# A key table of raw fp32 rows, fp32 transposes in two banks and fp32 weighted sums, in a windowed cross attention with FFN on eight cores

## The chip, the cores and the metric

One Trainium2 chip, all eight NeuronCores, one batch element on each; the cores exchange nothing. The time is that of the slowest core in microseconds of the device. Each core has TensorE (PE), VectorE (DVE), ScalarE (ACT), GpSimd (POOL) and SyncE (SP), a private SBUF and PSUM (8 banks of 512 fp32 columns on 128 partitions), and 16 DMA engines to HBM.

## The reference

```python
x = x + xattn(layernorm(x), ctx, seg)      # x (8, 224, 1024), ctx (8, 750, 1024)
x = x + ffn(layernorm(x))                  # binarized weight: sign(w) * mean|w| per row, and bias
def xattn(q, kv, seg):                     # 16 heads of 128, R = 64
    kv_c, q_c = kv @ W_kvc, q @ W_dq       # 256 and 384 wide
    q_nope, q_rope = q_c @ W_uq, rope(q_c @ W_qr)
    k_nope, v, k_rope = kv_c @ W_uk, kv_c @ W_uv, rope(kv_c @ W_kr)
    scores = (q_nope . k_nope + q_rope . k_rope) / sqrt(192)
    good = (k_ids <= seg) & (k_ids >= seg - 8)      # nine keys for each query
    return softmax(where(good, scores, -1e30)) @ v @ W_o
```

## The kernel before

Everything is kept transposed: features on partitions, the 224 positions as columns. The keys are absorbed: instead of k_nope the kernel multiplies the queries by W_uk, so that scores are taken against the 256 columns of kv_c.

**Precision by halves.** A matmul on operands of type fp32r goes through TensorE once; a plain fp32 matmul goes through twice, which the profile shows as two records. For fp32r the kernel splits an operand into a high half (the rounded value) and a low half (value minus high) and multiplies high x high, high x low and low x high (`three`, L981 to L984).

**Table.** For six chunks of 125 context rows TensorE forms kv_c (L1044, eight fp32 matmuls of 256 columns), turns it (L1021) and forms the rotated part (L1031). ACT copies the row whole (L468) and its high half (L473), DVE makes the low half (L765), and TensorE adds both into the mean of all rows (L1010, L1011; `mean_part`). DVE multiplies by cosine and sine (L755), POOL adds (L373). ACT's queue stores each chunk to a table in HBM: 128 rotated floats (the 64 twice), 256 high, 256 low, so TW = 640. Row 750 is the mean, for queries without a window. Between chunks DVE does the first layer norm's centring and the window and index work; `dq` (L1075) then runs on W_dq tiles of 128 x 512.

**Queries.** For eight head pairs p TensorE does qr and uq (L1110, nine fp32 matmuls), the rotation's swap (L1120) and, a pair late, the product with W_uk (`absorb`, twelve split matmuls, L982 to L984), whose halves ACT (L431) and POOL (L352) make from raw tiles. After each of pairs 1 to 6 POOL issues two indirect DMAs (`gather`, L377), each of which brings the 126 windowed keys of a tile of 14 queries into SBUF, twelve early ones (G_EARLY). POOL then waits until they have landed, makes the low rotated queries of the last pairs (L403), waits for the mask and issues four more. `rotate(7)` on DVE (L816, L818) waits for POOL's first two L403, since they read the buffer that it writes.

**Attention.** Sixteen tiles t, two to a round n. In a round TensorE's order is: turn keys of tile 2n+1 (`keys_t`: an fp32 transpose L1090 and four fp32r matmuls by the identity, L1092, into five blocks over banks 0 and 1), turn the scores of the round before (L1185), `score(2n)` (mask L1164, six products with kv_c halves L1171, `three` on the rotated part), turn the probabilities of round n-2 (L1193), keys of tile 2n+2, `score(2n+1)`, then `weighted` for the two tiles of round n-2: twelve split matmuls (L982 to L984) of gathered halves with probability halves. ACT copies turned keys (L503), scores (L555) and probabilities (L566) and takes the exponential (L545); DVE makes the low part of the rotated keys (L795), the softmax (L861 to L875), the low probabilities (L882) and the low weighted sums (L888). There is one set of key banks, so `keys_t(t)` waits for L795 of tile t-1, which on DVE stands behind the softmax. Filling matmuls (`warm`, L989, fixed counts) stand in the waits of the last two rounds.

**Value, wo, FFN.** `value` (W_uv) uses tiles that POOL split during attention, `project` and the code behind it 32 tiles of W_o, loaded as the eight slots of the raw buffer come free; SP's queue mixes in the FFN weight (eight blocks of 512 KB, both as stationary operand and, in row form, for the row norms). The row form (FFR) overwrites gathered rows: SP waits for the weighted sums of enough tiles before each block (L327). Everything is ordered by hand-written queues and semaphores.

## Time and profile before

| | before |
|---|---|
| median of 3 runs (lowest to highest) | 228.75 us (228.01 to 229.48) |
| the profiled execution: time / span of the slowest core | 228.16 / 226.3 us |
| spans of the eight cores | 219.1 to 226.3 us |
| PE / DVE / ACT / POOL busy | 202.4 / 134.9 / 114.3 / 84.1 us |
| chain that ended last | PE 52%, DVE 16%, DMA 15%, ACT 8%, issue 5% |
| DMA | 41.55 MB, mean 184 GB/s |
| a gather on POOL (L377), sixteen | 965 ns each |
| copy of turned keys on ACT (L503), 128x640, sixteen | 706 ns each |

A busy PE is one that has an instruction in the pipe; matmuls overlap, so that the start-to-start distance, not the duration, is what one costs. "Idle before" names what ended an engine's wait. The rows below are all of core 3, the slowest.

### The profile page before, as it was taken

The page shows a single profiled execution, that of the slowest core. Times are in us where ns is not written, and L with a number is a line of the kernel's source. Part 1 is how long each engine was busy: PE and PEld are TensorE (multiplying, and loading weights), DVE is VectorE, ACT ScalarE, POOL GpSimd, SP SyncE. Part 2 cuts the span into 40 slices and gives each one's busy share as a digit, 9 for nine tenths or more (in the row PEclk, how much of TensorE's full clock was granted, in tenths as well). Part 3 has the DMA queues.
Part 4 walks back from the last instruction along what each step waited for, and adds up shares of the span by engine and source line. Part 5 has one row for each costly group of instructions (what it writes and reads, how often), then busy time and mean ns, then how long its engine had stood idle before and what let it go on. Part 6 is the DMA issues. An engine that isn't in the chain of part 4 may idle for free.

```text
span 226.3 us, 3858 instructions; the slowest of 8 cores (219.1 to 226.3 us)
## 1 busy us (share of the span) xinstructions
PE 202.4 (89%) x1368; PEld 188.7 (83%) x1368; DVE 134.9 (60%) x302; ACT 114.3 (50%) x239; POOL 84.1 (37%) x86
## 2 busy tenths in 40 slices
PE   0789999999799998878999997899998996899993
PEld 0568888999799998778899987799988895899993
DVE  0001688542887769557778877456223859917585
ACT  0221315611664757657777764267489645502460
POOL 9801211105555664499920000024243657301312
PEclk9999999999999999999999999999999999699999
DMA  5999942567889889260333436065999999000004
GB/s 125 261 301 344 337 170 92 152 197 190 277 243 305 279 294 337 78 205 0 97 94 104 177 93 188 0 148 171 283 306 320 304 323 370 8 4 0 3 7 155
DMA packets 20617, 41.55 MB, mean 184 GB/s; under 512 B 2456, under 2 KB 8327, under 8 KB 20598
## 3 DMA queue, kind: packets, MB, share of 16 engines
q1 hardware_dynamic: 16746, 33.23, 46.7%
q0 software_dynamic: 1280, 5.24, 7.5%
q10 hardware_dynamic: 2572, 2.83, 4.3%
q8 instruction: 11, 0.18, 0.3%
q14 instruction: 8, 0.07, 0.1%
HBM read 38.46 MB, written 2.84 MB: 182 GB/s over the span
## 4 chain that ended last, share of the span: by engine, by line
PE 52%; DVE 16%; DMA 15%; ACT 8%; issue 5%; POOL 1%; SPq 1%; ACTq 0%; POOLq 0%
PE ps L1110 8%; PE ps L1044 6%; DMA w_raw<-in_wo 6%; PE ps L982 5%; DMA split_f<-in_ctx 5%; PE ps L1247 4%; PE ps L984 4%; PE ps L983 4%; PE ps L1075 4%; DMA w_raw<-in_uk 4%; DVE probs_t L882 2%; PE ps L1171 2%; PE ps L1288 2%; PE ps L1248 2%; ACT probs_t L566 2%
## 5 line engine op out<-in xcount | busy, mean ns | idle before, releaser
L352 POOL TENSOR_TENSOR w_low<-w_raw,w_high 128x512 fp32r<-128x512 f32 x32 | 42.9, 1342 | 78.5 <-ACT w_high L431 77.9
L1247 PE MATMUL ps<-heads_split,w_high 128*128 128x448 f32 x128 | 42.8, 389 | 3.7 <-DVE w_low L634 2.8
L431 ACT ACTIVATE w_high<-w_raw 128x512 fp32r<-128x512 f32 x40 | 24.9, 628 | 20.2 <-DMA w_raw<-in_wo 11.9
L1248 PE MATMUL ps<-heads_split,w_low 128*128 128x224 f32 x128 | 34.6, 270 | 0.0
L1044 PE MATMUL ps<-split_f 128*125 128x256 f32 x96 | 26.5, 417 | 7.9 <-DMA split_f<-in_ctx 7.9
L1247 PEld LDWEIGHTS ps<-heads_split,w_high 128*128 128x128 f32 x128 | 24.8, 194 | 7.2 <-DVE w_low L634 3.0
L1110 PE MATMUL ps<-parts,w_raw 128*128 128x224 f32 x144 | 28.6, 353 | 0.0
L1044 PEld LDWEIGHTS ps<-split_f 128*125 128x125 f32 x96 | 18.4, 205 | 11.3 <-DMA split_f<-in_ctx 8.9
L1110 PEld LDWEIGHTS ps<-parts,w_raw 128*128 128x128 f32 x144 | 26.6, 190 | 0.1
L1248 PEld LDWEIGHTS ps<-heads_split,w_low 128*128 128x128 f32 x128 | 25.3, 198 | 0.0
L634 DVE TENSOR_TENSOR w_low<-w_raw,w_high 128x512 fp32r<-128x512 f32 x16 | 13.2, 830 | 16.3 <-ACT w_high L431 16.0
L377 POOL DMA_INDIRECT gathered_split<-key_table,idx x16 | 15.4, 965 | 3.6 <-issue 3.1
L1288 PE MATMUL ps<-gathered_split,split 128*128 128x224 f32 x128 | 15.1, 277 | 0.3 <-POOL gathered_split L413 0.2
L1288 PEld LDWEIGHTS ps<-gathered_split,split 128*128 128x128 f32 x128 | 14.6, 192 | 0.6 <-POOL gathered_split L413 0.4
L1171 PE MATMUL ps<-split,parts_split 128*128 128x224 f32 x96 | 14.7, 288 | 0.0
L373 POOL TENSOR_TENSOR gathered<-parts 125x64 f32<-125x64 f32 x12 | 3.6, 319 | 28.1 <-DVE parts L755 28.1
L503 ACT ACTIVATE parts_split<-ps 128x640 fp32r<-128x640 f32 x16 | 11.3, 706 | 4.7 <-PE ps L1092 4.2
L765 DVE TENSOR_TENSOR gathered_split<-ps,gathered_split 125x256 fp32r<-125x256 f32 x6 | 2.5, 424 | 17.9 <-ACT gathered_split L473 17.9
L1171 PEld LDWEIGHTS ps<-split,parts_split 128*128 128x128 f32 x96 | 12.1, 192 | 0.2
L982 PE MATMUL ps<-probs_t,gathered_split 128*128 128x224 f32 x32 | 9.6, 299 | 2.5 <-DVE probs_t L882 2.3
L888 DVE TENSOR_TENSOR split<-ps,split 128x448 fp32r<-128x448 f32 x16 | 9.7, 620 | 2.8 <-ACT split L571 2.5
L571 ACT ACTIVATE split<-ps 128x448 fp32r<-128x448 f32 x16 | 8.6, 545 | 3.8 <-PE ps L984 2.5
(163 smaller groups left out, 468.6 us busy)
## 6 DMA issues: line engine op xcount, KB each, us to landing
w_raw<-in_wo SPq DMA_DIRECT2D x32, 256.0 KB
gathered<-in_ffn SPq DMA_DIRECT2D x8, 512.0 KB, 3.5
split_f<-in_ff SPq DMA_DIRECT2D x8, 512.0 KB, 6.8
w_raw<-in_uq SPq DMA_DIRECT2D x16, 192.0 KB
split_f<-in_ctx SPq DMA_DIRECT2D x5, 500.0 KB, 13.0
w_raw<-in_uk SPq DMA_DIRECT2D x8, 256.0 KB
w_raw<-in_uv SPq DMA_DIRECT2D x8, 256.0 KB
w_raw<-in_dq SPq DMA_DIRECT2D x6, 256.0 KB
```

The lines of the kernel that those rows point to most:

```text
L352: pool.tensor_tensor(WLO[:, u % NW, 0:WIDTH[u]], WRAW[:, u % NW, 0:WIDTH[u]], WHI[:, u % NW, 0:WIDTH[u]].bitcast(f32), ALU.subtract).then_ ...
L377: pool.indirect_dma_start(out=G[:, t, :].bitcast(f32), out_offset=None, in_=table, in_offset=bass.IndirectOffsetOnAxis(ap=IDX[:, t:t + 1], ...
L431: act.activation(WHI[:, u % NW, 0:WIDTH[u]], WRAW[:, u % NW, 0:WIDTH[u]], ACT.Copy).then_inc(S["w_hi_act"], 1)
L503: act.activation(KT[:, t % KTR, 0:1 + 2 * KV, :], TURNED_KEYS, ACT.Copy).then_inc(S["kt_hi"], 1)
L634: dve.tensor_tensor(WLO[:, u % NW, 0:WIDTH[u]], WRAW[:, u % NW, 0:WIDTH[u]], WHI[:, u % NW, 0:WIDTH[u]].bitcast(f32), ALU.subtract).then_i ...
L982: pe.matmul(out_, whi, xhi, start=first, stop=False)
L1044: last = pe.matmul(PS[0:CK, 6 + e, 0:KVC], CTX[:, c, CK * k:CK * (k + 1)], KVW[:, k, :], start=(k == 0), stop=(k == KD - 1))
L1110: last = pe.matmul(dst, raw_tile(u, k), QCF[:, k, :], start=(k == 0), stop=(k == KC - 1))
L1171: pe.matmul(dst, KT[:, t % KTR, (K_LO if zk else K_HI) + w - 1, :], queries, start=False, stop=False)
L1247: pe.matmul(out_, whi, x2, start=first, stop=False)
L1248: return pe.matmul(out_[:, 0:N], wlo, x2[:, 0:N], start=False, stop=final)
L1288: return pe.matmul(psn(ff_bank[m]), w, Y[:, k, z, :], start=(k == 0 and z == 0), stop=(k == KD - 1 and z == 1))
```

## The change

The table holds the row itself, 128 rotated floats and 256 of kv_c in fp32 (TW = 384), all six chunks in SBUF and one store for each. The low half of a row and the mean matmuls of each chunk go; POOL sums the chunks and one fp32 matmul forms the mean. A tile of keys is turned by three fp32 transposes into bank 0 or 1 by parity, ACT copies the high halves of all 384 columns and DVE makes all low halves (before, only the rotated part needed one after turning); keys are turned one tile further ahead, and the ring of key buffers grows from 3 to 4. The probabilities are copied whole, and a weighted sum is one fp32 matmul for each 128 columns. Fourteen gathers are early instead of twelve, the seventh pair of them before the last `uk` split. The row-form FFN blocks are loaded in the order 7, 6, 0 to 5, the first two ahead of any weighted sum, block 5 only when all sixteen tiles are done.

```diff
-HI, LO = 2 * R, 2 * R + KVC
-TW = LO + KVC
+TW = 2 * R + KVC
+GATH_N = 10240
-KTR = 3
+KTR = 4
-G_EARLY = 2 * (PAIRS - 2)
+G_EARLY = 2 * (PAIRS - 1)
...
+        def turned_keys(t):
+            return PS[:, t % 2, 0:KW].rearrange("p (w n) -> p w n", n=128)
...
                 if u == FFR_FROM:
-                    for m in range(KD):
-                        sp.wait_ge(S["pv_mm"], -(-(m + 1) * D // TW))
-                        sp.dma_start(FFR[:, m, :], ffn[:, D * m:D * (m + 1)]).then_inc(ff_dma[m], 16)
+                    sp.wait_ge(S["mask_ready"], 1)
+                    for m in (KD - 1, KD - 2, *range(KD - 2)):
+                        if m < KD - 2:
+                            tiles = min(NT, -(-(m + 1) * D // TW))
+                            sp.wait_ge(S["pv_mm"], tiles)
+                        sp.dma_start(FFR[m], ffn[:, D * m:D * (m + 1)]).then_inc(ff_dma[m], 16)
...
             for c in range(NC):
                 e = c % 2
+                if c:
+                    pool.wait_ge(S["row_full"], c + 1)
+                    if c > 1:
+                        pool.wait_ge(S["mean_sum"], c - 1)
+                    pool.tensor_tensor(ROW_SUM[0:CK, :], ROW[0:CK, 0, :] if c == 1 else ROW_SUM[0:CK, :], ROW[0:CK, c, :],
+                                       ALU.add).then_inc(S["mean_sum"], 1)
...
-                if 0 < p < PAIRS - 1:
+                if p:
                     gather(2 * p - 2)
                     gather(2 * p - 1)
                 split(at("uk", p))
...
-                act.dma_start(table[CK * c:CK * (c + 1), HI:TW], ROW[0:CK, c % NR, :].bitcast(f32)).then_inc(row_dma[c % NR], 16)
-                act.dma_start(table[CK * c:CK * (c + 1), 0:HI], ROPE[0:CK, c % NR, :]).then_inc(row_dma[c % NR], 16)
+                act.dma_start(table[CK * c:CK * (c + 1), :], ROWS[0:CK, c, :]).then_inc(row_dma, 16)
...
-                act.activation(ROW_F[0:CK, :], PS[0:CK, 6 + e, 0:KVC], ACT.Copy).then_inc(S["row_full"], 1)
...
-                act.activation(ROW[0:CK, c % NR, 0:KVC], PS[0:CK, 6 + e, 0:KVC], ACT.Copy).then_inc(S["row_hi"], 1)
+                act.activation(ROW[0:CK, c, :], PS[0:CK, 6 + e, 0:KVC], ACT.Copy).then_inc(S["row_full"], 1)
...
-                act.activation(KT[:, t % KTR, 0:1 + 2 * KV, :], TURNED_KEYS, ACT.Copy).then_inc(S["kt_hi"], 1)
+                act.activation(KT[:, t % KTR, 0, :, :], turned_keys(t), ACT.Copy).then_inc(S["kt_hi"], 1)
...
-                dve.wait_ge(S["row_hi"], c + 1)
-                dve.tensor_tensor(ROW[0:CK, c % NR, KVC:2 * KVC], PS[0:CK, 6 + e, 0:KVC], ROW[0:CK, c % NR, 0:KVC].bitcast(f32),
-                                  ALU.subtract).then_inc(S["row_lo"], 1)
...
-                dve.tensor_tensor(KT[:, t % KTR, K_ROPE_LO, :], PS[:, 0, 0:128], KT[:, t % KTR, K_ROPE, :].bitcast(f32),
+                dve.tensor_tensor(KT[:, t % KTR, 1, :, :], turned_keys(t), KT[:, t % KTR, 0, :, :].bitcast(f32),
                                   ALU.subtract).then_inc(S["kt_lo"], 1)
...
+                if p == PAIRS:
+                    keys_low(0)
                 for h in range(2 if p else 0):
                     if h and p == PAIRS - 1:
                         rotate(p)
-                        keys_low(0)
...
-            def probs_low(n):
...
-            def mean_part(c):
...
+            def mean_row():
+
+                pe.wait_ge(S["mean_sum"], NC - 1)
+                pe.matmul(PS[0:1, 1, 0:KVC], ONES[0:CK, 0:1], ROW_SUM[0:CK, :], start=True, stop=True).then_inc(S["mean_mm"], 1)
...
                 pe.wait_ge(g_dma[t], 16)
-                if t:
-                    pe.wait_ge(S["kt_lo"], t)
-                pe.transpose(PS[:, 0, 0:128], G[:, t, 0:HI].bitcast(f32), IDENT)
-                for w in range(2 * KV):
-                    last = pe.matmul(TURNED_KEYS[:, 1 + w, :], G[:, t, HI + 128 * w:HI + 128 * (w + 1)], IDENT_R[:, :], start=True, stop=True)
+                if t >= 2:
+                    pe.wait_ge(S["kt_lo"], t - 1)
+                for w in range(1 + KV):
+                    last = pe.transpose(turned_keys(t)[:, w, :], G[:, t, 128 * w:128 * (w + 1)], IDENT)
...
                 for d in range(KV):
-                    vhi, vlo = (G[:, t, o + 128 * d:o + 128 * (d + 1)] for o in (HI, LO))
-                    phi, plo = (PT[:, t % PTR, z, :, :, :].rearrange("p h g q -> p (h g q)") for z in range(2))
-                    last = three(psn(pv_bank(t), d), vhi, vlo, phi, plo, True, True)
+                    last = pe.matmul(psn(pv_bank(t), d), G[:, t, 2 * R + 128 * d:2 * R + 128 * (d + 1)],
+                                     PT[:, t % PTR, :, :, :].rearrange("p h g q -> p (h g q)"), start=True, stop=True)
...
             for n in range(NB):
-                keys_t(BT * n + 1)
+                if n < NB - 1:
+                    keys_t(BT * n + 2)
                 if n:
                     turn(n - 1)
                 score(BT * n)
                 if n >= LAG:
                     probs_t(n - LAG)
                 if n < NB - 1:
-                    keys_t(BT * n + 2)
+                    keys_t(BT * n + 3)
```

GpSimd at the end of the query stage, before: the last `uk` splits (L352), the low rotated queries (L403) and the gathers (L377).

```order
L377 DMA gathered_split<-key_table,idx 128x640 x2
L352 TENSOR_TENSOR w_low<-w_raw,w_high 128x512
L377 DMA gathered_split<-key_table,idx 128x640 x2
L352 TENSOR_TENSOR w_low<-w_raw,w_high 128x512 x2
L403 TENSOR_TENSOR heads_split<-tmp,heads_split 64x32x7 x3
L377 DMA gathered_split<-key_table,idx 128x640 x4
L349 CAST w_high<-w_raw 128x512
```

The same place in the changed program (L380 is the gather, L405 the low rotated queries).

```order
L380 DMA gathered<-key_table,idx 128x384 x2
L352 TENSOR_TENSOR w_low<-w_raw,w_high 128x512
L380 DMA gathered<-key_table,idx 128x384 x2
L352 TENSOR_TENSOR w_low<-w_raw,w_high 128x512
L405 TENSOR_TENSOR heads_split<-tmp,heads_split 64x32x7 x3
L380 DMA gathered<-key_table,idx 128x384 x2
L349 CAST w_high<-w_raw 128x512
```

Two gathers have moved between the last two splits, ahead of the low rotated queries and of the wait for all early gathers that stands there.

TensorE in one round of attention after the change, from one pair of weighted sums (L1175) to the next; L1064 turns keys, L1158 scores and L1166 probabilities.

```order
L1175 MATMUL ps<-probs_t,gathered 128x224 x4
L1064 MATMUL ps<-consts,gathered 128x128 x3
L1158 MATMUL ps<-consts,parts 112x128 x2
L1137 MATMUL ps<-query_onehot,mask 128x224
L1144 MATMUL ps<-split,parts_split 128x224 x6
L961 MATMUL ps<-heads_split,parts_split 128x224
L962 MATMUL ps<-heads_split,parts_split 128x224
L963 MATMUL ps<-heads_split,parts_split 128x224
L1166 MATMUL ps<-consts,parts 128x112 x2
L1064 MATMUL ps<-consts,gathered 128x128 x3
```

The ten instructions that turn two tiles of keys (1 + 4 for each) are now six, and the twelve behind them for the weighted sums of two tiles are four; the rest stands as before.

## Rows read from the trace of the kernel before

**Rows 1.** Windows: busy us by engine (instructions), granted clock, DMA share, GB/s.

```profile
100.00:145.00 45.00, 40.36 (x342) 38.12 (x342) 33.34 (x80) 29.98 (x65) 13.90 (x15) 1.00 0.32 100
145.00:158.00 13.00, 12.74 (x104) 12.70 (x105) 7.42 (x19) 8.29 (x22) 3.87 (x3) 1.00 0.47 127
158.00:190.00 32.00, 31.02 (x193) 28.52 (x192) 16.11 (x19) 21.32 (x39) 14.46 (x11) 1.00 0.98 314
```

**Rows 2.** The chain that ended last: start us, us, what.

```profile
22.49 0.48 PE ps L1044 x2
23.20 1.30 PE ps L1044 x6
```

**Rows 3.** Timeline: start us, us, engine, line, operation, xcount, [idle before <-releaser].

```profile
32.11 0.36 DVE L755 TENSOR_TENSOR parts<-ps,consts 125x64 f32<-125x64 f32 x2
...
33.28 0.42 DVE L765 TENSOR_TENSOR gathered_split<-ps,gathered_split 125x256 fp32r<-125x256 f32 x1 [0.82 <-ACT gathered_split L473]
...
37.09 0.36 DVE L755 TENSOR_TENSOR parts<-ps,consts 125x64 f32<-125x64 f32 x2
...
37.50 1.40 PE L1075 MATMUL ps<-gathered,w_raw 128*128 128x224 f32 x6 [0.37 <-DVE parts L755]
```

**Rows 4.** Timeline of ACT, its wait for a weight tile.

```profile
56.25 0.63 ACT L431 ACTIVATE w_high<-w_raw 128x512 fp32r<-128x512 f32 x1 [4.03 <-DMA w_raw<-in_uk]
```

**Rows 5.** Key table: gathers' landing times; timeline of POOL and DVE.

```profile
DMA to landing us min/median/max: 4.0/5.2/6.5
...
83.83 2.51 POOL L352 TENSOR_TENSOR w_low<-w_raw,w_high 128x512 fp32r<-128x512 f32 x2 [1.66 <-ACT w_high L431]
...
88.45 1.36 POOL L403 TENSOR_TENSOR heads_split<-tmp,heads_split 64x224 fp32r<-64x224 f32 x2 [2.12 <-ACT heads_split L509]
...
89.96 0.38 DVE L816 TENSOR_TENSOR tmp<-ps,consts 128x224 f32<-128x224 f32 x1
```

**Rows 6.** Timeline of PE, first scores to first weighted sums.

```profile
95.66 0.27 PE L984 MATMUL ps<-heads_split,parts_split 128*128 128x224 f32 x1
...
101.08 0.30 PE L1090 MATMUL ps<-consts,gathered_split 128*128 128x128 f32 x1 [1.18 <-DVE parts_split L795]
...
105.00 0.37 PE L982 MATMUL ps<-probs_t,gathered_split 128*128 128x224 f32 x1
```

**Rows 7.** Timeline of PE, one round; chain, a head pair's fp32 matmuls.

```profile
127.90 0.37 PE L982 MATMUL ps<-probs_t,gathered_split 128*128 128x224 f32 x1
...
129.44 0.30 PE L1090 MATMUL ps<-consts,gathered_split 128*128 128x128 f32 x1
...
129.98 0.39 PE L1185 MATMUL ps<-consts,parts 128*112 128x128 f32 x2
...
133.35 0.37 PE L982 MATMUL ps<-probs_t,gathered_split 128*128 128x224 f32 x1 [0.56 <-DVE probs_t L882]
...
48.23 3.42 PE ps L1110 x18
```

**Rows 8.** DVE groups by form (busy us, mean ns); L875 (ns min/median/max).

```profile
L842 DVE TENSOR_TENSOR split<-ps,split 128x448 fp32r<-128x448 f32 x16 | 9.2, 616 | 0.0
...
L882 DVE TENSOR_TENSOR probs_t<-ps,probs_t 64x224 fp32r<-64x224 f32 x16 | 6.2, 390 | 4.1 <-ACT probs_t L566 3.9
...
L795 DVE TENSOR_TENSOR parts_split<-ps,parts_split 128x128 fp32r<-128x128 f32 x16 | 4.6, 290 | 7.3 <-ACT parts_split L503 5.5 <-issue 1.6
...
L875 DVE TENSOR_TENSOR parts<-parts,stat x8: 424/425/1039, 99.7 to 139.1; 112x256 f32<-112x256 f32 x8
```

**Rows 9.** Timeline of PE at the end of attention.

```profile
142.28 0.37 PE L982 MATMUL ps<-probs_t,gathered_split 128*128 128x224 f32 x1 [0.59 <-DVE probs_t L882]
...
145.26 0.35 PE L982 MATMUL ps<-split,w_high 128*128 128x224 f32 x1 [0.31 <-DVE split L888]
```

**Rows 10.** Windows of 1 us, four such, after PE idled from 191 to 193.

```profile
193.00:194.00 1.00, 0.80 (x3) 0.77 (x4) 1.00 (x3) 0.97 (x3) 0.66 (x1) 0.63 0.00 0
...
196.00:197.00 1.00, 1.00 (x6) 0.90 (x6) 1.00 (x3) 0.00 (x0) 0.00 (x0) 0.66 0.00 0
```

More of the change, by code:

```diff
@@ L197, in program @@
         o += 4 * N
-        FFR = GF[:, 0:KD * D].rearrange("p (b n) -> p b n", b=KD)
+        FFR = [GF[:, D * m:D * (m + 1)] if m < KD - 2 else GF[:, GATH_N - D * (KD - m):GATH_N - D * (KD - m - 1)] for m in range(KD)]
         PRE = GF[:, o:o + PW]
         PEN = [GF[0:QG, o + PW + NGRP * WIN * i:o + PW + NGRP * WIN * (i + 1)].rearrange("p (g j) -> p g j", j=WIN) for i in range(3)]
-        assert G_EARLY * TW <= o
-        assert o + PW + 3 * NGRP * WIN <= NT * TW and PAIRS // 2 * TW <= o
+        assert NT * TW <= (KD - 2) * D and o + PW + 3 * NGRP * WIN <= GATH_N
         QC_N, NOPE_N, RSP_N = KC * N, 8 * N, 4 * N
@@ L259, in program @@
         g_dma = [sem(f"g_dma{i}") for i in range(NT)]
-        row_dma = [sem(f"row_dma{i}") for i in range(NR)]
+        row_dma = sem("row_dma")
         ff_dma = [sem(f"ff_dma{i}") for i in range(FF_LOADS)]
@@ L382, in _ @@
                 if p == 1:
-                    for i in range(NR):
-                        pool.wait_ge(row_dma[i], 32 * (1 + (NC - 1 - i) // NR))
-                    pool.wait_ge(mean_dma, 32)
+                    pool.wait_ge(row_dma, 16 * NC)
+                    pool.wait_ge(mean_dma, 16)
                     pool.wait_ge(S["idx_ready"], 1)
@@ L783, in query_scale @@
                 dve.tensor_tensor(QCF[:, m, :], psn(qc_bank[m]), RSTD[:, :], ALU.mult).then_inc(S["qc_f"], 1)
-            query_scale(0)
-            dve.wait_ge(S["mean_hi"], 1)
-            dve.scalar_tensor_tensor(out=MEAN[:, KVC:2 * KVC], in0=PS[0:1, 1, 0:KVC], scalar=1.0 / LK, in1=MEAN[:, 0:KVC].bitcast(f32),
-                                     op0=ALU.mult, op1=ALU.subtract).then_inc(S["mean_lo"], 1)
-            for m in range(1, KC):
+            for m in range(KC):
                 query_scale(m)
@@ L875, in softmax_norm @@
                 dve.tensor_tensor(sm, sm, sums[:, :, None].to_broadcast([ROWS_S, BT * GPT, KG]), ALU.mult).then_inc(S["sm_norm"], 1)
-            def probs_low(n):
-                dve.wait_ge(S["pt_hi"], n + 1)
-                for g in range(GPT):
-                    half = slice(KG * g, KG * (g + 1))
-                    high, low = (PT[half, BT * n % PTR:BT * n % PTR + BT, z, :, g, :] for z in range(2))
-                    ins = dve.tensor_tensor(low, PS[half, 5, 0:BT * ROWS_S].rearrange("p (i h q) -> p i h q", i=BT, q=QG), high.bitcast(f32),
-                                            ALU.subtract)
-                ins.then_inc(S["pt_lo"], 1)
             def sums_low(t):
@@ L1148, in _ @@
                     keys_t(0)
+                    keys_t(1)
                 if p:
@@ L1170, in score @@
                         queries = QL[:, zq, w - 1, GPT * t:GPT * (t + 1), :, :].rearrange("p g h q -> p (g h q)")
-                        pe.matmul(dst, KT[:, t % KTR, (K_LO if zk else K_HI) + w - 1, :], queries, start=False, stop=False)
+                        pe.matmul(dst, KT[:, t % KTR, zk, w, :], queries, start=False, stop=False)
                 if t == 0:
@@ L1175, in score @@
                 rotated = [QR[:, z, GPT * t:GPT * (t + 1), :, :].rearrange("p g h q -> p (g h q)") for z in range(2)]
-                last = three(dst, KT[:, t % KTR, K_ROPE, :], KT[:, t % KTR, K_ROPE_LO, :], *rotated, False, True)
+                last = three(dst, KT[:, t % KTR, 0, 0, :], KT[:, t % KTR, 1, 0, :], *rotated, False, True)
                 last.then_inc(S["s_mm"], 1)
```

101 lines of the change are left out of this document (41 added, 60 removed).

## The prediction

> **What bounds the kernel now.** I read the windows by stage first. In attention (100 to 145 us) TensorE is busy 40.4 of 45 us at full clock and DMA 0.32 of the time; in 145 to 158 DMA moves 127 GB/s, and in 158 to 190 it is at 0.98 and 314 GB/s [rows 1]. So attention is a matter of instructions and waits, and the stage behind it one of bytes. Those bytes are asked for only as the value projections free their weight slots, so an earlier end of attention moves the whole rest of the kernel forward. That is my main lever, and what hangs in the way of it is the place where attention starts. The chain, the timelines and the groups by form then give the terms. All are taken from one execution of 228.16 us (span 226.3); the median of the runs is 228.75, 0.6 above, and I take each term off the median.
>
> **Table and dq stage.** Between the last matmul of one context chunk and the first of the next the chain has 23.20 - (22.49 + 0.48) = 0.23 us: the two mean matmuls [rows 2]. Five of these leave ahead of dq. One stop of TensorE changes with them: the first dq matmul starts at 37.50, released by VectorE's L755 at 37.09, and that stands behind mask and index work which begins when the low half of chunk 4 (L765) ends, at 33.28 + 0.42 = 33.70 [rows 3]. With L765 gone this work starts behind the previous L755 (32.11 + 0.36), itself three mean parts (0.7) earlier, at about 31.8; it keeps its 37.09 - 33.70 = 3.4 us and L755 comes at 35.2, or when its PE input is there, about 35.4. The dq matmuls then start near 35.85, 1.65 earlier. The new mean matmul is fp32 over 256 columns: two passes of 1.30/6 = 0.22 [rows 2] against 0.23 for the pair it replaces, 0.2 more. GpSimd's five row sums, one for each chunk, hide beside its sixteen passes (3.5). **Term 1: -1.45** (bounds -1.0, if VectorE is slowed by the sums, to -1.7).
>
> **Bytes from 50 to 98 us.** A gather moves 384 instead of 640 floats a row. ScalarE waited 4.03 us for uk tile 1 [rows 4]. A part of that wait belongs to gathers issued beside it: 0.4 of two gathers of 128 x 2560 bytes is 0.26 MB, at the 314 GB/s of [rows 1] 0.8 us. I take **term 2: -0.3** (0 to -1.4, as uk tiles 6 and 7 could also come earlier), since most of the wait is latency.
>
> **Start of attention.** Here the change puts a new wait. Gathers 12 and 13 are now issued between the low halves of uk tiles 6 and 7, and GpSimd then waits for all 14 before it does the low rotated queries (L403), for which VectorE's last rotation (L816) waits. Times below are in coordinates of before, that is, without terms 1 and 2. GpSimd starts tile 6 at 83.83, about 0.7 earlier with fewer bytes, takes 2.51/2 = 1.25, issues two gathers (1.2 each): the second starts near 85.8. It lands 4.0 to 6.5 us later, median 5.2 [rows 5]; the data queues are full of uv loads then, so 91.1. Two L403 take 1.36, so L816 starts at 92.5 and not 89.96 [rows 5]. Queued behind it on VectorE are the rest of the rotation, one low query half, the keys of tile 0, two more query halves, the last low rotation and the keys of tile 1. With 0.616 for a query half of 448 columns and 0.290 for 128 columns [rows 8], 384 columns are 0.55; with 0.8 for the rotation (L816's 0.38 twice) and 0.4 for the low rotation, of as many columns, the queue is 4.1 long and ends at 96.6. TensorE needs the keys of tile 1 for the second score, which ends near 98.05 rather than 95.66 + 0.27 = 95.93 [rows 6]: +2.1. TensorE idles some 4 us before it, and the one stretch of before where it idled for long was followed by four windows of 1 us with clocks of 0.63 down to 0.50 and back to 0.66, 1.7 us of work lost [rows 10]; half of this is hidden by VectorE's queue: +0.7. From there to the first weighted sum before took 105.00 - 95.93 = 9.07, with a stop of 1.18 for the keys behind VectorE's softmax [rows 6]. The keys are now turned a tile ahead in two banks, so only the waits for the first two score copies are left: 7.6, that is -1.45. **Term 3: +1.35** (-2.0 if the gather lands before 88.4, +2.7 if it lands at 6.5 on a cold clock).
>
> **Rounds.** From weighted sum to weighted sum a round is 133.35 - 127.90 = 5.45 us late on, with 0.56 of it a wait for the low probabilities [rows 7]. TensorE's list: five key turns take 129.98 - 129.44 = 0.54 and become three at the pace of the transposes behind them (about 0.115 each), 0.35, twice a round: -0.38. Twelve split matmuls (129.44 - 127.90 less the wait for the first, 1.44) become four fp32 ones of two passes at 3.42/18 = 0.19, 1.52: +0.08. So 5.16 of work becomes 4.85, and the low probabilities (L882, twice 0.390 [rows 8], and the wait) vanish. VectorE's loop is then two key halves (1.10), maximum and subtract of 256 columns (0.87, at L875's 0.425 each), the exponential on ScalarE (0.5), sum, reciprocal and product (1.1) and two low sums of 448 columns (1.23): 4.8 too. I take 4.95. While GpSimd splits uv weights the product L875 takes 1.04 instead of 0.42 [rows 8], so the first two rounds become 5.45 and 5.3; they were 6.05 and 5.95. **Term 4: 0.6 + 0.65 + 3 x 0.5 = -2.75** (0, if VectorE's loop gets gaps, to -4).
>
> **End of attention.** Before, the last weighted sums start at 142.28 behind low probabilities, 8.93 behind those of the last round, and the value stage starts at 145.26 [rows 9]. Both low steps (0.8 each) leave the chain; the sixteen filling matmuls, whose number is fixed, hold 0.4 of it. **Term 5: -1.2** (-0.5 to -1.7).
>
> Further on: two of eight weight blocks for the row norms are now loaded before all others and the last two only behind tiles 14 and 16, where they met 13 at most. Cost taken as 0: DMA stands nearly still at the end of attention and runs at 127 GB/s behind it [rows 1]; without this cover it is the second rival. ScalarE's copies get shorter and are waited for nowhere in the new rounds.
>
> Sum: -1.45 - 0.3 + 1.35 - 2.75 - 1.2 = -4.35. **228.75 - 4.35 = 224.4 us** (0.52).
>
> **Rivals.** (a) The gather costs nothing: it lands early, or VectorE's queue is not what the score waits for. For it: 88.45 was free of such waits in the same loaded stretch. Against: the median of landings. The second score then ends 0.6 earlier than before, and the clock holds: 3.4 less, **221.0** (0.23). (b) The gain is given back to DMA: two blocks of 0.52 MB fall into the stage that runs at 314 GB/s [rows 1], 3.3 us: **227.7** (0.18). For it: that stage is full to the end. Against: it is not full until 158. (c) **Slower.** The clock falls in the rounds. Each round has six fp32 transposes where eight of ten turns were ordinary matmuls, and fewer waits elsewhere. A fall costs 1.7 as in [rows 10]; one in each of eight rounds gives 13.6, **238**; it decides from four falls on (224.4 + 6.8 = 231.2). Against it: windows of 100 to 145 us, which hold fp32 transposes of scores and probabilities, are at 1.00 [rows 1]. Chance 0.05. The Trainium skill, TensorE: Matmul & The Clock Gate, Part 4 (PE-mode transpose), says that transposes do not count as busy TensorE and the full clock does not engage in them; by it alone the time would be that of (c), by the rows it is the forecast. The 0.02 left is for a plain slowing elsewhere.
>
> **Numbers.** The range holds the forecast, most of (a) and (b), and the bounds of terms 2 to 4: (a) with 1.2 more from term 2 is 219.8, (b) with 0.5 for a later landing 228.2. Faster or slower counts from 1%, 2.3 us, which is what a measurement can tell: below 226.5 lie (a), nearly all of the forecast and a little of (b), 0.78; within, the most of (b), 0.16; above 231.0, (c), 0.06.
>
> **What will show it.** Two low rotations of GpSimd that start more than 4 us behind the last early gather, and TensorE idle ahead of the second key pair (else term 3 falls, and (a) holds). Rounds of 4.9 to 5.1 with TensorE not waiting for keys or probabilities; a round still near 5.45 means VectorE's loop is the bound. A first dq matmul near 35.9. A value stage 4 to 5 us earlier, with the wo stage as long as before; if it is longer, (b). A granted clock below 1.00 between 100 and 140 us would be (c). The forecast is wrong altogether if VectorE's key halves take far more than 0.55.

## The result, and the profile after

The changed kernel takes **222.12 us** (median of four runs, 221.35 to 222.82) and the kernel before 229.12 beside it (four runs): a ratio of 0.971, 95% interval 0.965 to 0.977. Forecast were 224.4 and a ratio of 224.4 / 228.75 = 0.981. So the sign and the range held, and the size was too small by 2.3 us. A second job on another chip gave 0.964 (0.959 to 0.970). Now and then an execution of any of these kernels runs in a slower state with a lower granted clock on some cores; the ratios leave such executions out, the medians hold them.

| | before | after |
|---|---|---|
| profiled execution: time / span of the slowest core | 228.16 / 226.3 us | 221.73 / 219.9 us |
| PE / DVE / ACT / POOL busy | 202.4 / 134.9 / 114.3 / 84.1 us | 197.5 / 131.1 / 108.7 / 87.4 us |
| DMA moved | 41.55 MB | 38.68 MB |

The windows by stage of the changed kernel answer to [rows 1]; the first three cover the start of attention, the second lying inside the first. The columns are the window, its length, busy time of PE, PEld, DVE, ACT and POOL with instructions, granted clock, DMA share and GB/s.

```profile
85.00:95.00 10.00, 5.59 (x41) 4.82 (x40) 6.94 (x17) 5.52 (x12) 3.84 (x6) 0.96 0.75 251
92.00:95.00 3.00, 2.76 (x18) 2.35 (x18) 2.48 (x6) 0.49 (x1) 2.44 (x3) 0.85 0.76 286
95.00:100.00 5.00, 4.75 (x32) 4.42 (x31) 1.87 (x4) 1.80 (x5) 4.75 (x7) 0.75 0.24 77
100.00:140.00 40.00, 38.89 (x303) 37.77 (x303) 29.47 (x65) 26.74 (x66) 10.35 (x11) 1.00 0.25 76
140.00:153.00 13.00, 13.00 (x106) 12.89 (x106) 7.99 (x19) 8.94 (x23) 4.22 (x4) 1.00 0.63 176
153.00:185.00 32.00, 29.67 (x185) 27.32 (x184) 17.20 (x19) 21.45 (x38) 15.06 (x12) 1.00 0.99 316
```

Attention (100 to 140) still stands at full clock, with TensorE busy 97% of it where it was 90%. In the stage behind it DMA is at 0.63 and not 0.47; the last FFN block, issued at 137.6 in this execution and landed 3.6 us later, now reaches into it. Ahead of attention there are ten microseconds in which TensorE is busy for only 5.6, and five behind them at a clock of 0.75.

The cores do different waits at the start of a run: the first rotated product of the context comes anywhere from 15.2 to 20.8 us, whatever the kernel. So I compare stretches, each as the median over the eight cores of one profiled execution, and only then the whole. "Queries to second score" runs from the first query matmul to the start of the second score's last one.

| us | before | after | forecast change | measured change |
|---|---|---|---|---|
| first rotated product to dq | 19.91 | 18.41 | -1.65 | -1.50 |
| dq to queries | 10.56 | 10.94 | +0.2 | +0.38 |
| queries to second score | 46.86 | 50.36 | +2.5 | +3.50 |
| to first weighted sums | 9.33 | 8.01 | -1.45 | -1.32 |
| five rounds | 28.38 | 23.40 | -2.75 | -4.98 |
| last round's sums to value stage | 11.92 | 10.72 | -1.2 | -1.20 |
| value stage | 11.50 | 11.50 | 0 | 0.00 |
| wo stage | 43.63 | 43.38 | 0 | -0.25 |
| the rest | 22.92 | 23.22 | 0 | +0.30 |

(+2.5 is the 2.1 and 0.7 of term 3, less term 2.) The column of changes adds up to -5.1 us, less than the 7.0 between the two medians. In the job on the second chip the median core of a run went from 222.4 to 215.8 us, 6.6 less, and the slowest from 224.6 to 217.8, and the profile of that job (experiment 1) has stretches that add up to -7.0 against the same column of before: its way to the second score is 49.46 us, 0.9 less than in the table, and its wo stage 42.44, 0.94 less. So a single execution says where time goes within about 1 us in these two stretches, and to some hundredths in the rounds.

**The start of attention** has the new wait. POOL's timeline:

```profile
82.86 0.95 POOL L380 DMA_INDIRECT gathered<-key_table,idx  x1 [0.27 <-DMA gathered<-key_table,idx]
83.82 1.30 POOL L352 TENSOR_TENSOR w_low<-w_raw,w_high 128x512 fp32r<-128x512 f32 x1
88.81 1.35 POOL L405 TENSOR_TENSOR heads_split<-tmp,heads_split 64x224 fp32r<-64x224 f32 x2 [3.69 <-DMA gathered<-key_table,idx]
```

GpSimd has its split done at 85.12 and stands for 3.69 us until the last early gather lands, 5.9 us after its issue at 82.86. Before it stood 2.12 us at this place, for ScalarE [rows 5]. VectorE and then TensorE stand behind it:

```profile
90.19 0.39 DVE L805 TENSOR_TENSOR tmp<-ps,consts 128x224 f32<-128x224 f32 x1 [2.20 <-POOL heads_split L405]
...
91.46 0.55 DVE L784 TENSOR_TENSOR parts_split<-ps,parts_split 128x384 fp32r<-128x384 f32 x1
```

```profile
92.15 0.52 PE L1064 MATMUL ps<-consts,gathered 128*128 128x128 f32 x3 [2.98 <-DVE parts_split L784]
```

TensorE had nothing to do for 2.98 us; the granted clock behind it is 0.85 from 92 to 95 us and 0.75 from 95 to 100, that is, a part of the time at the lower level of 1.2 GHz.

**A round** on TensorE, here the fifth and last, from one pair of weighted sums to the next, answers to [rows 7]. Left out are the rows of the rotated part's three products:

```profile
124.04 1.68 PE L1175 MATMUL ps<-probs_t,gathered 128*128 128x224 f32 x8
125.56 0.38 PE L1158 MATMUL ps<-consts,parts 128*112 128x128 f32 x2
125.78 0.26 PE L1137 MATMUL ps<-query_onehot,mask 128*128 128x224 bf16 x1
125.81 0.91 PE L1144 MATMUL ps<-split,parts_split 128*128 128x224 f32 x6
...
126.90 0.36 PE L1166 MATMUL ps<-consts,parts 112*128 112x112 f32 x2
127.09 0.26 PE L1137 MATMUL ps<-query_onehot,mask 128*128 128x224 bf16 x1
127.12 0.91 PE L1144 MATMUL ps<-split,parts_split 128*128 128x224 f32 x6
...
128.20 1.68 PE L1175 MATMUL ps<-probs_t,gathered 128*128 128x224 f32 x8
```

Nowhere in it is a bracket with a releaser. Eight passes of weighted sums take 125.56 - 124.04 = 1.52, as costed. Rounds are 4.81 us long and the last one 128.20 - 124.04 = 4.16, as no tile of keys is left to turn in it.

### The profile page after: what moved, and what is told of

Its sections match the earlier page's. It is cut to its first block, busy times and chain, and to the rows that moved or that the text cites. A ratio compares the mean times of both kernels' runs of the same rounds, so it can differ in the third digit from the quotient of the medians.

```text
span 219.9 us, 3668 instructions; the slowest of 8 cores (215.1 to 219.9 us)
## 1 busy us (share of the span) xinstructions
PE 197.5 (90%) x1294; PEld 186.1 (85%) x1294; DVE 131.1 (60%) x279; ACT 108.7 (49%) x232; POOL 87.4 (40%) x91
## 2 busy tenths in 40 slices
DMA packets 19579, 38.68 MB, mean 176 GB/s; under 512 B 2425, under 2 KB 8296, under 8 KB 19560
## 4 chain that ended last, share of the span: by engine, by line
PE 60%; DMA 18%; DVE 10%; ACT 4%; issue 4%; POOL 3%; POOLq 0%; ACTq 0%
PE ps L1019 9%; PE ps L1082 6%; DMA w_raw<-in_wo 6%; PE ps L1220 6%; PE ps L1175 6%; PE ps L1144 5%; DMA gathered<-key_table,idx 5%; PE ps L1048 4%; PE ps L961 3%; DMA w_raw<-in_uk 3%; DMA split_f<-in_kvc 3%; PE ps L963 3%; PE ps L962 3%; PE ps L1221 3%; PE ps L1261 2%
## 5 line engine op out<-in xcount | busy, mean ns | idle before, releaser
L352 POOL TENSOR_TENSOR w_low<-w_raw,w_high 128x512 fp32r<-128x512 f32 x32 | 42.0, 1312 | 75.9 <-ACT w_high L433 75.3
L1019 PE MATMUL ps<-split_f 128*125 128x256 f32 x96 | 25.3, 410 | 7.9 <-DMA split_f<-in_kvc 7.9
L380 POOL DMA_INDIRECT gathered<-key_table,idx x16 | 15.7, 983 | 3.5 <-issue 2.2
L1144 PE MATMUL ps<-split,parts_split 128*128 128x224 f32 x96 | 15.4, 297 | 0.0
L751 DVE TENSOR_TENSOR parts<-ps,consts 125x64 f32<-125x64 f32 x12 | 2.1, 219 | 22.1 <-DMA consts<-in_cst 18.1
L1175 PE MATMUL ps<-probs_t,gathered 128*128 128x224 f32 x64 | 13.6, 356 | 0.3 <-ACT probs_t L561 0.3
L376 POOL TENSOR_TENSOR gathered<-parts 125x64 f32<-125x64 f32 x12 | 5.0, 433 | 21.5 <-DVE parts L751 21.5
L1144 PEld LDWEIGHTS ps<-split,parts_split 128*128 128x128 f32 x96 | 12.7, 200 | 0.3
L1175 PEld LDWEIGHTS ps<-probs_t,gathered 128*128 128x128 f32 x64 | 11.5, 190 | 0.6 <-ACT probs_t L561 0.6
L1064 PE MATMUL ps<-consts,gathered 128*128 128x128 f32 x48 | 8.4, 290 | 3.1 <-DVE parts_split L784 3.0
```

The source lines that it names most:

```text
L352: pool.tensor_tensor(WLO[:, u % NW, 0:WIDTH[u]], WRAW[:, u % NW, 0:WIDTH[u]], WHI[:, u % NW, 0:WIDTH[u]].bitcast(f32), ALU.subtract).then_ ...
L380: pool.indirect_dma_start(out=G[:, t, :], out_offset=None, in_=table, in_offset=bass.IndirectOffsetOnAxis(ap=IDX[:, t:t + 1], axis=0)).the ...
L1019: last = pe.matmul(PS[0:CK, 6 + e, 0:KVC], CTX[:, c, CK * k:CK * (k + 1)], KVW[:, k, :], start=(k == 0), stop=(k == KD - 1))
L1144: pe.matmul(dst, KT[:, t % KTR, zk, w, :], queries, start=False, stop=False)
L1175: last = pe.matmul(psn(pv_bank(t), d), G[:, t, 2 * R + 128 * d:2 * R + 128 * (d + 1)], PT[:, t % PTR, :, :, :].rearrange("p h g q -> p (h ...
```

## The experiments

Each was run beside the kernel before. Differences are in the stretches of the table above, and "five rounds" are always those of the table. Diffs are cut to what matters; "..." marks what is left out.

**1. The change once more, on the chip of the next three.**

> The changed kernel once more, as the yardstick for the three beside it. Both theories: ratio to before near 0.971; rounds of attention of 4.8 us on every core, 23.4 us from the first weighted sum to that of the last round, GpSimd waiting 3 to 4 us for the early gathers ahead of its low rotated queries.

Measured: 219.55 us against 227.65, ratio 0.964 (0.959 to 0.970). The rounds are again 4.81 and 4.16, the stretch to the second score 49.46.

**2. The seventh pair of gathers behind the wait again.**

```diff
-G_EARLY = 2 * (PAIRS - 1)
+G_EARLY = 2 * (PAIRS - 2)
...
-                if p:
+                if 0 < p < PAIRS - 1:
                     gather(2 * p - 2)
```

> The changed kernel with twelve early gathers instead of fourteen; 12 to 15 come behind the low rotated queries, as before the change. Theory (the wait for gather 13 holds the first scores): GpSimd's wait of 3.4 to 3.7 us shrinks below 1, the second score ends 2.5 to 3.5 us earlier, the granted clock stays at 1.00 there, and the time falls by 2.5 to 3.5 us against the changed kernel, to a ratio near 0.958 to before. Rival (VectorE's queue or the weights' DMA hold the start anyway, or the later stage of bytes takes the gain back): within 0.7 us of the changed kernel.

Measured: **217.04 us**, ratio 0.954 (0.947 to 0.961), 2.5 us below the change (the median of the four holds one of 242.52; without it it is 216.34, 3.2 below). The stretch to the second score is 46.64, 3.7 less than in the changed kernel's profile and 2.8 less than in experiment 1. What follows it is within 0.1 of the table (8.11, 23.40, 10.72). A later run of the same kernel gave 0.955 (0.949 to 0.960), with 47.80 to the second score, so the pair costs 1.7 to 3.7 there by these four profiles. GpSimd was expected to wait less than 1 us; it still stands 2.6 to 2.9 us at this place on all eight cores, but for ScalarE, as in the kernel before, and its low rotations start 2.2 to 2.9 us earlier, counted from the first query matmul, than in the two profiles of the change. So the two early gathers are a loss within a gain: they give nothing back later, since tiles 12 and 13 are needed only in the last rounds.

**3. One bank for turned keys, turned in the order of before; the rest of the change stays.**

```diff
-            return PS[:, t % 2, 0:KW].rearrange("p (w n) -> p w n", n=128)
+            return PS[:, 0, 0:KW].rearrange("p (w n) -> p w n", n=128)
...
-                if t >= 2:
-                    pe.wait_ge(S["kt_lo"], t - 1)
+                if t:
+                    pe.wait_ge(S["kt_lo"], t)
...
-                if n < NB - 1:
-                    keys_t(BT * n + 2)
+                keys_t(BT * n + 1)
...
```

ScalarE's and VectorE's queues and the second turn of a round are put back in the same way.

> The changed kernel, but keys are turned into one bank and no further ahead than before the change (the wait for the keys of the tile before stays). Three fp32 transposes, fp32 sums and unsplit probabilities remain. Theory (the second bank and the look-ahead take the waits for keys out of the rounds): rounds return to 5.2 to 5.6 us late and more early on, 3 to 5 us in all are lost. Rival (the shorter list of TensorE alone makes the rounds shorter): rounds stay at 4.8 to 4.9 and the time within 1 us of the changed kernel.

Measured: 224.76 us, ratio 0.989 (0.984 to 0.994): 5.2 us above the change in the same job. The five rounds take 25.67 and not 23.40, the way to the first sums 8.68 and not 7.88 (experiment 1's). The first round takes 5.58, the next three 5.02 and the last 4.69, where 5.2 to 5.6 had been expected late on. PE's timeline has the key wait back:

```profile
113.11 1.68 PE L1169 MATMUL ps<-probs_t,gathered 128*128 128x224 f32 x8
115.73 0.52 PE L1059 MATMUL ps<-consts,gathered 128*128 128x128 f32 x3 [0.94 <-DVE parts_split L781]
```

In the stretches 3.1 us are seen (2.27 and 0.80). The median core of a run has 219.9 against 215.8, 4.1 more, and the slowest core 222.9 against 217.8; what lies between the 3.1 and these was not traced to a stretch. The two banks, with the order that they allow, carry 2.27 of the 4.98 gained in the rounds. The other 2.71 belong to the rest of the change; experiment 4 finds 1.42 of it for the sums and probabilities alone.

**4. Only the weighted sums in fp32, in the kernel before.** The low half of the values is left out (the sums take the high halves), and with it the low probabilities.

```diff
-            def probs_low(n):
...
-                    last = three(psn(pv_bank(t), d), vhi, vlo, phi, plo, True, True)
+                    last = pe.matmul(psn(pv_bank(t), d), G[:, t, HI + 128 * d:HI + 128 * (d + 1)].bitcast(f32),
+                                     PT[:, t % PTR, :, :, :].rearrange("p h g q -> p (h g q)"), start=True, stop=True)
```

> The kernel before with one part of the change: weighted sums as fp32 matmuls with unsplit probabilities, without the low probabilities on VectorE. It leaves the low half of the gathered values out of the sums (the table still holds halves), so its time, not its output, is what counts. Theory: TensorE's list gets 0.08 us longer a round, the wait for low probabilities goes (0.2 to 0.5 a round), and 0.8 twice leaves the end of attention: late rounds 5.25, 28.4 us of rounds become 26.5 to 27.5, the end of attention 10.5 instead of 11.9, 2.5 to 3 us in all, ratio 0.988. Rival (the wait only moves to the keys, which stand behind the softmax on VectorE): rounds as before, gain 1.3 or less.

Measured: 225.75 us, ratio 0.997 (0.991 to 1.003), not told from no change; the 0.988 that was expected lies outside. Stretches: five rounds 26.96 (-1.42), last sums to value stage 10.72 (-1.20, all of term 5). The first two rounds stay long (5.92 and 5.94) and the late ones shrink to 5.20 and 4.68. So term 5 belongs to this part of the change alone, and within it to the low probabilities, since the sums in fp32 are 0.08 longer for a pair of tiles (1.52 against 1.44). The 2.6 us of the stretches do not show in the whole; the wo stage was 0.4 longer and the way to the second score 0.8 in this profile, neither of which this edit touches. That these hid the gain in the whole is likely, and not shown.

**5. More work for VectorE in each round.**

```diff
                 dve.wait_ge(S["kt_hi"], t + 1)
+                if t % BT and t > 1:
+                    spare = TMP[:, :, :].rearrange("p b n -> p (b n)")[:, 0:KW].rearrange("p (w n) -> p w n", n=128)
+                    dve.tensor_tensor(spare, turned_keys(t), KT[:, t % KTR, 0, :, :].bitcast(f32), ALU.subtract)
```

> The changed kernel with one more VectorE subtract of 128x384 in each round of attention, into a scratch buffer, ahead of the low key half of the second tile (0.55 us of VectorE by the prediction's estimate). Theory: with the change a round is TensorE's own list, 4.81 us, and VectorE has slack, also while GpSimd splits; the five rounds from the first pair of weighted sums to the sixth stay at 23.4 in all and the value stage begins where it does in the changed kernel, within 0.3. Rival (the prediction's step): VectorE's loop is as long as TensorE's, about 4.8; then each round becomes 5.3, the five rounds 26, and the value stage comes 2.5 later.

Measured: rounds 4.81, the last 4.44, five 23.68; 221.67 us in one run. The theory held, the rival fell. Only the last round, whose TensorE list is 4.16, got longer, by 0.28: the slack of VectorE has an end. VectorE's timeline of one round, the added row being L786:

```profile
112.75 0.55 DVE L786 TENSOR_TENSOR tmp<-ps,parts_split 128x384 f32<-128x384 f32 x1
113.22 0.55 DVE L787 TENSOR_TENSOR parts_split<-ps,parts_split 128x384 fp32r<-128x384 f32 x1
113.69 1.15 DVE L873 TENSOR_TENSOR split<-ps,split 128x448 fp32r<-128x448 f32 x2
114.75 0.55 DVE L787 TENSOR_TENSOR parts_split<-ps,parts_split 128x384 fp32r<-128x384 f32 x1
115.21 0.42 DVE L855 TENSOR_REDUCE stat<-ps 112x4 f32<-112x256 f32 x1
115.66 0.42 DVE L857 TENSOR_TENSOR parts<-ps,stat 112x256 f32<-112x256 f32 x1
116.57 0.42 DVE L865 TENSOR_REDUCE stat<-parts 112x4 f32<-112x256 f32 x1 [0.48 <-ACT parts L540]
117.02 0.18 DVE L867 RECIPROCAL stat<-stat 112x4 f32<-112x4 f32 x1
117.24 0.42 DVE L869 TENSOR_TENSOR parts<-parts,stat 112x256 f32<-112x256 f32 x1
117.58 0.55 DVE L786 TENSOR_TENSOR tmp<-ps,parts_split 128x384 f32<-128x384 f32 x1
```

Read by starts, an instruction of 0.55 costs 0.47 (113.22 - 112.75) and the pair of 448 columns 1.06 for 1.15. This is not so where the next one reads the result: L857 starts 0.45 behind L855, which is 0.42 long. The loop with the added 0.47 is 117.58 - 112.75 = 4.83, so without it it is 4.36 at most, against TensorE's 4.81.

**6. More work for TensorE in each round.**

```diff
                         weighted(t)
+                    warm(4, s_bank(n - 1))
```

> The changed kernel with four filling matmuls (128 columns, 0.11 us each) behind the weighted sums of each round from the third on. Theory: TensorE's list binds, so each of the rounds becomes 4.81 + 0.44 = 5.25, the five rounds 25.6, the value stage comes 2.6 later. Rival: another engine's loop or the latency of the softmax holds a round, and TensorE's list is only as long by chance; then the rounds stay below 4.95 and the five below 24.2.

Measured: rounds 5.23, the last 4.57, five 25.49: +0.42 for each, where 0.44 were put in. TensorE's own list is what a round is. The value stage comes later by 2.3 (stretches). The time of the one run is 221.74, in the range of the changed kernel (218.70 to 222.82 over two chips), so this too is read from the stretches alone.

**7. TensorE kept busy in the stall.**

```diff
                 if p < PAIRS:
                     swap(p)
+                else:
+                    warm(24, 4)
```

> The changed kernel with 24 filling matmuls (2.6 us) behind the last products with W_uk, in the stretch where TensorE idles some 3 us for the first keys' low half. The wait itself stays. Theory: the clock does not fall behind it (1.00 instead of 0.75 in the windows that follow), and the time from the second score to the first weighted sums, with the second score itself, gets about 0.7 us shorter, the prediction's price for a cold clock; the value stage 0.7 to 1.2 earlier. Rival: the queue of VectorE hides the slower matmuls and nothing changes (0 to 0.2).

Measured: 219.87 us in one run; to the second score 48.89, against 50.36 and 49.46 in the two profiles of the change. PE's timeline and the windows of this kernel:

```profile
92.94 2.80 PE L968 MATMUL ps<-ident_r 128*128 128x128 f32 x24
95.58 0.51 PE L1064 MATMUL ps<-consts,gathered 128*128 128x128 f32 x3
```

```profile
95.00:100.00 5.00, 4.49 (x36) 3.89 (x35) 3.44 (x7) 1.96 (x5) 3.92 (x5) 1.00 0.92 321
```

The wait is as long as before: the first score begins 45.83 us behind the first query matmul, 45.5 to 46.2 in the seven profiles with the stall. From there to the second score's last product it takes 3.06 (difference of the medians), in those seven 3.9 to 4.3 (median 4.14). So of the stall's price **1.1 us is the clock**, and the rival (hidden by VectorE) fell; 0.7 had been taken. The changed kernel's windows of the same place are the first ones shown above, at 0.85 and 0.75.

**8. Only one of GpSimd's five row sums.** The mean row then lacks four chunks.

```diff
-                if c:
+                if c == NC - 1:
                     pool.wait_ge(S["row_full"], c + 1)
...
```

> The changed kernel with only the last of GpSimd's five row sums (leaves out chunks 1 to 4 from the mean row). Theory: the sums slow the VectorE products beside them (0.72 instead of 0.30 us for one), which is why the dq stage began 1.50 and not 1.65 us earlier; without them the way from the first rotated product to dq is 0.15 to 0.4 shorter than the changed kernel's 18.41, and nothing changes behind it. Rival: the sums run beside work that is not on the path, and it stays at 18.4 within 0.1.

Measured: 18.32 and not 18.41 from the first rotated product to dq; 220.27 us in one run. The rival held: the sums cost 0.1 on the path. The theory had seen something real, though: the VectorE instruction L719 took 0.72 us beside a sum in the changed kernel, and the same one 0.30 here. It was only not what dq waited for.

**9. The eight FFN blocks in the order 0 to 7.**

```diff
-                    for m in (KD - 1, KD - 2, *range(KD - 2)):
+                    for m in range(KD):
```

> The changed kernel with the eight row-form FFN blocks in the order 0 to 7, so that blocks 5, 6 and 7 (1.57 MB) all wait for the weighted sums of tile 16. Theory: DMA is idle before the end of attention and has room behind it, so the order costs nothing: value and wo stages (11.5 and 42.6 us) as in the changed kernel within 0.5. Rival (the prediction's second): the bytes that move behind the end of attention come out of a full DMA at 314 GB/s, 1.05 MB more are 3.3 us on the wo stage.

Measured: 225.56 us in one run, the profiled one. The value stage takes 14.33 (12.5 to 16.7 on the eight cores) where the changed kernel has 11.50 on nearly all; the wo stage, 42.2, is like that of the other kernels with the change (41.97 to 43.38). The theory fell by 2.8 us, the size of the rival, though a stage earlier than the rival put it. ACT's and PE's timelines:

```profile
147.27 0.63 ACT L433 ACTIVATE w_high<-w_raw 128x512 fp32r<-128x512 f32 x1 [3.25 <-DMA w_raw<-in_wo]
```

```profile
148.71 0.35 PE L961 MATMUL ps<-split,w_high 128*128 128x224 f32 x1 [2.26 <-DVE heads_split L894]
```

The first W_o tile, issued behind three blocks, took 6.45 us in the chain of waits. ScalarE's queue is in order: its split of that tile stands ahead of the copies of the value stage, and so three blocks at the wrong place stop TensorE, 2.26 us in this row. The tile waits for the bytes that were issued just ahead of it: DMA is at 0.96 and 268 GB/s from 140 to 145 us, and 1.57 MB at that rate are 5.9 us. But it is not the stage that runs at 314 GB/s that gets longer, as the rival had it, since DMA falls to 0.28 behind the stop:

```profile
140.00:145.00 5.00, 5.00 (x44) 5.00 (x43) 2.35 (x6) 2.15 (x6) 0.00 (x0) 1.00 0.96 268
150.00:155.00 5.00, 5.00 (x33) 4.99 (x33) 3.05 (x8) 2.97 (x9) 1.98 (x2) 0.74 0.28 91
```

A second part of the price is the clock, 0.74 in this window. On cores 2, 4, 6 and 7 the granted clock fell behind the stop (1.78 to 3.33 us), 1.7 us of full clock lost on each, and their value stages take 15.0 to 16.7 us. On the other four (stops of 0.81 to 1.95) it stayed at 1.00, and the stages take 12.5 to 13.6. The median of 14.33 lies between the two groups.

**10. Three edits together:** experiment 2, twelve filling matmuls in the rest of the stall, and seven instead of sixteen in the last round.

```diff
-            warm(16, 0)
+            warm(7, 0)
             probs_t(NB - 1)
```

> The changed kernel with three edits: the seventh pair of gathers behind GpSimd's wait again (twelve early ones), 12 filling matmuls (1.3 us) behind the last products with W_uk, and 7 instead of 16 filling matmuls between the sums of round 6 and the last turn of probabilities. Theory: GpSimd's wait goes (3.5 us less to the second score, as in the run that did this alone), a clock that falls in the 1.6 us that are left idle is kept up (0 to 0.3 more), and the last turned probabilities, which stood ready 1.1 us before the sixteen matmuls had run out, come 0.9 to 1.0 earlier: from the last round's sums to the value stage 9.8 instead of 10.72. In all 4.5 below the changed kernel: 216.3 to 217.5 where the changed kernel has 221 to 222. Rival: with fewer filling matmuls the clock falls or the VectorE chain behind is the bound, and the stage stays at 10.7; then 217 to 218.

> The changed kernel with the seventh pair of gathers behind GpSimd's wait again, once more, beside the kernel that also has the filling matmuls changed: 0.95 of the kernel before, as in its first run; the kernel with the three edits should be 0.9 to 1.2 us below it if both of the other edits are worth what the theory says, and at most 0.3 below if they are worth nothing.

Measured, five rounds each: 217.41 us, ratio **0.951** (0.944 to 0.958), and 217.37, ratio 0.955 (0.949 to 0.960), for the kernel of experiment 2. A difference of 0.9 to 1.2 had been expected, and the medians show none. The fixed filling was on the path: in the changed kernel the last probabilities are turned as soon as it runs out,

```profile
132.61 2.06 PE L968 MATMUL ps<-ident_r 128*128 128x128 f32 x16
134.51 0.38 PE L1166 MATMUL ps<-consts,parts 112*128 112x112 f32 x2
```

though VectorE had them ready at 133.06 + 0.43 = 133.49,

```profile
133.06 0.43 DVE L866 TENSOR_TENSOR parts<-parts,stat 112x256 f32<-112x256 f32 x1
```

and with seven the stretch from the last sums to the value stage is 9.78 and not 10.72 on the median core. The median core of a run is 211.8 us against 213.2, but the slowest core has the same 215.5: in the time of the kernel this 0.9 us is not resolved. The clock filling behind the last products is worth 0.2 to 0.4 (3.20 from the start of the first score to the second's last product, 3.37 and 3.60 without), also within the scatter.

## Why the forecast was right in sign and too small

**The step that failed is the size of term 4.** It measured 2.2 us more than forecast, and experiments 3 to 6 show why. The whole came out 2.3 us lower than forecast, but that these two numbers agree is partly luck: terms 1 to 3 came out dearer, and a shorter wo stage, which the forecast did not have, made up for it.

**Term 1, -1.45: the mechanism is right, the size 0.3 too large.** dq starts 1.50 earlier (1.65 forecast), and the mean costs 0.38 and not 0.2. GpSimd's sums explain 0.1 of it (experiment 8); the rest was not followed.

**Term 2, -0.3: not seen.** Up to the last product with W_uk the seven profiles with fourteen early gathers have 42.1 to 42.8 us from the first query matmul, and before has 42.11. Fewer gathered bytes made nothing earlier here. That the wait for uk tiles is all latency would fit this, and no run shows it.

**Term 3, +1.35: the mechanism held link by link, and was under-priced.** GpSimd waited for the gather on all eight cores (2.5 to 4.0 us). In the chain shown its low rotations started 88.81 - 82.86 = 5.95 behind the last gather's issue, VectorE's rotation behind it, and TensorE's second key pair behind that. The second score came 3.5 later (2.6 to 3.5 over the profiles), where 2.8 less term 2, 2.5, was forecast. The clock's part is 1.1 and not 0.7. The key waits that vanish gave 1.32 of 1.45. Both together are +2.18 in the changed kernel's profile and +1.15 in experiment 1's, where +1.05 was forecast with term 2 in it. Rival (a), that the gather costs nothing, is false, and experiment 2, which takes the pair out of the wait, is the nearest to what it would have been: 217.0.

**Term 4, -2.75: it measured -4.98.** TensorE's list was priced well, 4.85 against 4.81. What I put on top of it was wrong in three places. (i) VectorE's loop was taken as 4.8 and the round as 4.95; it is 4.36 or less, because I summed durations: by their starts the two key halves cost 0.93 and not 1.10, the two low sums 1.06 and not 1.23, and sum, reciprocal and product 1.01 and not 1.1 (experiment 5). So the 0.1 that I put on top of two loops of nearly the same length had no ground, and with the 0.04 of TensorE's list it makes 0.14 too much in each of the third and fourth rounds. (ii) The first two rounds were to stay 5.45 and 5.3, held by L875 at 1.04 beside GpSimd's splits. L866, the same instruction now, is even slower once, and both rounds are 4.81 (DVE's L866, ns min/median/max):

```profile
L866 DVE TENSOR_TENSOR parts<-parts,stat x8: 424/425/1535, 101.0 to 133.1; 112x256 f32<-112x256 f32 x8
```

The 1535 ns fall in the first of the five rounds; in the second it takes 0.42 us on six of the eight cores, so half of what I had feared was no longer there. What takes in the slow one is argued, not isolated: the lag of two rounds between a score and its sums leaves room for a late VectorE as long as its loop is shorter than TensorE's on the mean. With one bank (experiment 3) the first round was 5.58, with two banks and 0.47 us more of VectorE work (experiment 5) it stayed 4.81. That was 0.64 + 0.49. (iii) I priced all five rounds as having six key turns. With keys a tile further ahead, the last has none: 4.16, 0.79 less than 4.95. Together 2 x 0.14 + 0.64 + 0.49 + 0.79 = 2.20, and 2.75 + 2.20 = 4.95 of the 4.98.

**Term 5, -1.2: it measured -1.20,** and comes with the unsplit probabilities (experiment 4). That it is right to the hundredth is luck: the filling matmuls held 0.94, not the 0.4 that I named.

**The cost taken as 0,** the loads: no cost showed, but for this order of the blocks only. The value stage is as long as before, and the wo stage is rather shorter: 41.97 to 43.38 us (median 42.56) in the eleven profiles with the change, 43.63 and 44.05 in the two without it (before and experiment 4). This 1.1 us or so was in no term, the kernel before has 42.7 to 47.3 on its single cores, and no experiment shows what made it. What I named as cover, an idle DMA, isn't what protects them: experiment 9 has the same cover and loses 2.8. It is that two blocks go ahead of attention, so that only one is left to be issued when the W_o tiles are asked for. Rival (b) was false for this kernel. Without one line of it, it would have been right in size, though in another stage and by another way.

**Rival (c), the clock falling in the rounds: false.** The granted clock is 1.00 from 100 to 140 us, with six fp32 transposes in each round. The rule of the Trainium skill, TensorE: Matmul & The Clock Gate, Part 4 (PE-mode transpose), that transposes do not count as busy TensorE, did not take effect in this mix of transposes and matmuls. Ahead of the rounds the clock fell behind a stop of 3 us, and stayed up once filling matmuls covered the stop (experiment 7).

**Not explained:** the last stretch is 0.1 to 0.5 us longer in each kernel with the change. The output's eight stores land in 2.2 us (median) and not 1.8, and one of their issues took 1.7 us in the changed kernel's profile. No experiment was made on it.

## What to carry to other kernels

Decide first which engine's instruction list equals the round, by starts and not durations, and test it by adding half a microsecond to one engine at a time: two runs here settled that the round is TensorE's list. Then count that list for each round in program order, as the last one can be shorter than the rest. A wait that is moved forward in an in-order queue (here all early gathers before the next GpSimd work) costs what the last of them takes to land beyond the wait that stood there anyway, plus the clock of the engine at the end of the chain; take out of an otherwise good change the part that only moves work earlier for nobody. Where a queue of loads is reordered, the order can be what the gain hangs on: price the variant without it.

## What the runs showed of the hardware

- After a stop of TensorE of 3 us the granted clock was 0.85 and then 0.75 for some 8 us, 1.1 us of it lost on the path; 24 small matmuls in the stop kept it at 1.00. Stops of like length did not all end so: in experiment 9 the clock fell behind one of 1.78 us and stayed at 1.00 behind one of 1.95, and where it fell 1.7 us of full clock were lost.
- VectorE instructions of one queue overlapped by 0.08 to 0.09 us (0.55 long, 0.47 apart at 384 columns; 1.15 for two of 448, 1.06 to the next), but not where the next one reads the result (0.42 long, 0.45 apart).
- An fp32 transpose of 128 columns costs TensorE 0.11 us (three in 0.33 us in the chain of waits), no more than the fp32r matmuls by the identity did (0.54 for one transpose and four of them before); an fp32 matmul of 224 columns costs 1.52 / 4 = 0.38, three split ones 1.44 / 4 = 0.36.
- A VectorE product of 0.425 us took up to 1.535 us while GpSimd was splitting (GpSimd busy 9.60 of the 10 us from 100 to 110), and that round was no longer than the others.
